# Running maxima in two halves, a copy moved ahead of an exponential, and a new spacing of three kinds of TensorE work in a fused decoder layer

## The diff under test

Three things change. The `tensor_tensor` instructions of the running maxima are each split in two, one per key tile of the pair, and each half waits for the half of the same tile one step before. ScalarE copies a filled `q` after the first exponential of the block instead of after the second (fills of the first slot only). On TensorE `row(1)` stands ahead of two of the four `before_max` groups that preceded it, and of a block's 34 value matmuls 15, 10 and 9 stand before `max_columns`, between it and `row`, and after `row`, where there were 20, 8 and 6.

```diff
                 for j in range(PAIRS):
                     exps(g, j)
-                    if j in (1, 3):
-                        for what, n, i, _ in FILLS[g][(FIRST, SECOND)[j // 2]]:
+                    if j in (0, 3):
+                        for what, n, i, _ in FILLS[g][(FIRST, SECOND)[j // 3]]:
                             if what == "q":
                                 high_q(n, i)
...
-                chain.wait()
-                if j < PAIRS - 1:
-                    chain.mark(nc.vector.tensor_tensor(now, new, now, ALU.max))
-                else:
+                if j == PAIRS - 1:
                     at_least(dve, cols_ready, g - APART)
-                    nc.vector.tensor_tensor(tops[:, :, 0:width], new, now, ALU.max).then_inc(tops_done, 1)
+                for i in range(2):
+
+                    dve.wait_ge(vchain, chain.count - (1 - i if j == PAIRS - 1 else 1))
+                    if j < PAIRS - 1:
+                        chain.mark(nc.vector.tensor_tensor(now[:, i, :], new[:, i, :], now[:, i, :], ALU.max))
+                    else:
+                        nc.vector.tensor_tensor(tops[:, i, 0:width], new[:, i, :], now[:, i, :], ALU.max).then_inc(tops_done, 1)
...
-                pe.wait_ge(tops_done, g - APART + 1)
+                pe.wait_ge(tops_done, 2 * (g - APART + 1))
...
-            for j in range(2, PAIRS):
-                before_max(1, j)
+            before_max(1, 2)
+            before_max(1, 3)
             row(1)
+            before_max(1, 4)
+            before_max(1, 5)
             for g in range(1, LASTB):
                 terms(g)
-                values(g - 1, range(0, 20))
+                values(g - 1, range(0, 15))
                 max_columns(g + 1)
-                values(g - 1, range(20, 28))
+                values(g - 1, range(15, 25))
                 row(g + 1)
-                values(g - 1, range(28, len(UNITS)))
+                values(g - 1, range(25, len(UNITS)))
```

## The computation

```python
def cross(x, context, Wq, Wk, Wv, Wo, bo):         # x: 100 queries, context: 1444 keys, 16 heads of 64
    q, k, v = heads(x @ Wq), heads(context @ Wk), heads(context @ Wv)
    attn = softmax(einsum('bqhd,bkhd->bhqk', q, k) / 8, axis=-1)
    return einsum('bhqk,bkhd->bqhd', attn, v).reshape(...) @ Wo + bo

x = x + self_attention(layernorm(x), wq, wk, wv)   # rotary positions, causal
x = x + cross(layernorm(x), ctx_768, Wq, Wk, Wv, Wo, bo)
x = x + ternary_ffn(layernorm(x), ternary_weight, bias, act_scale)
```

## The kernel as it stood

| what | value |
| --- | --- |
| time, median of 3 runs | 162.06 us (161.78 to 162.06) |
| the profiled execution's own time | 161.83 us |
| its span on the slowest core | 160.1 us (cores 159.3 to 160.1) |
| PE busy / share of the ending chain | 96% / 86% |
| DVE, ACT, POOL busy | 56%, 65%, 73% |
| granted clock of TensorE | 0.999 to 1.0 on every core |
| one exponential of a pair (L642) | 555 ns mean |
| one `tensor_tensor` of a pair (L892): 128x468, 128x400 | 646 ns, 576 ns |
| 20 value matmuls (L1254) in the chain | 2.15 to 2.21 us |

### Profiler output for the unedited kernel

The page is one execution under the profiler, slowest core; times in us unless marked ns, Lnnn a source line. Parts: engine busy times, 40 slices in busy tenths (PEclk is TensorE's granted clock), DMA queues, the critical chain, the costliest instruction groups (busy, mean ns, idle before and its releaser), DMA issues.

```text
span 160.1 us, 3566 instructions; the slowest of 8 cores (159.3 to 160.1 us)
## 1 busy us (share of the span) xinstructions
PE 153.6 (96%) x1354; PEld 144.5 (90%) x1354; DVE 90.4 (56%) x198; ACT 104.8 (65%) x199; POOL 116.5 (73%) x97
## 2 busy tenths in 40 slices
PE   8997998999999999999999999999999999999994
PEld 5675988989999999999989999998999989998973
DVE  2578881663758255371834648274653665648653
ACT  4515587978959688774948779393944737768410
POOL 2547776899899999969998695939999199790001
PEclk9999999999999999999999999999999999999999
DMA  5999505000000000000000001415500000000000
GB/s 102 255 227 307 138 17 147 4 0 2 0 4 2 0 4 0 0 4 0 0 0 4 0 0 53 110 43 186 128 0 0 4 0 0 0 4 13 0 4 13
DMA packets 5578, 7.10 MB, mean 44 GB/s; under 512 B 1218, under 2 KB 4506, under 8 KB 5562
## 3 DMA queue, kind: packets, MB, share of 16 engines
q1 hardware_dynamic: 5562, 6.88, 16.1%
HBM read 5.36 MB, written 0.11 MB: 34 GB/s over the span
## 4 chain that ended last, share of the span: by engine, by line
PE 86%; DVE 8%; issue 2%; ACT 1%; POOL 0%; DVEq 0%; POOLq 0%
PE banks L1167 35%; PE banks L1254 26%; PE banks L1119 6%; PE banks L1215 4%; DVE runs L892 4%; PE banks L1044 4%; PE banks L1091 2%; PE banks L1159 2%; DVE tops L895 2%; PE banks L1080 2%; PE banks L1226 2%; PE banks L1022 1%; PE banks L1055 1%; DVE runs L888 1%; ACT q_hi L633 0%
## 5 line engine op out<-in xcount | busy, mean ns | idle before, releaser
L498 POOL TENSOR_TENSOR pr_lo<-full,pr_hi 128x936 fp32r<-128x936 f32 (+5 forms) x39 | 78.0, 2015 | 15.1 <-ACT pr_hi L650 13.6
L642 ACT ACTIVATE full<-banks 128x468 f32<-128x468 f32 (+2 forms) x84 | 41.8, 555 | 11.8 <-PE banks L1167 11.1
L650 ACT ACTIVATE pr_hi<-full 128x936 fp32r<-128x936 f32 (+2 forms) x42 | 38.0, 978 | 0.1
L1167 PE MATMUL banks<-q_hi,cT_hi 96*128 96x234 f32 (+2 forms) x168 | 32.8, 277 | 0.0
L1167 PE MATMUL banks<-q_lo,cT_hi 96*128 96x234 f32 (+2 forms) x168 | 32.5, 275 | 0.0
L1167 PE MATMUL banks<-q_hi,cT_lo 97*128 97x234 f32 (+2 forms) x168 | 29.7, 286 | 0.4 <-ACT q_hi L633 0.4
L1254 PE MATMUL banks<-pr_hi,cN_hi 128*97 128x234 f32 (+2 forms) x168 | 27.1, 270 | 0.0
L1167 PEld LDWEIGHTS banks<-q_hi,cT_hi 96*128 96x128 f32 x168 | 25.6, 192 | 0.4 <-ACT full L642 0.4
L1254 PE MATMUL banks<-pr_hi,cN_lo 128*96 128x234 f32 (+2 forms) x154 | 25.8, 272 | 0.0
L1167 PEld LDWEIGHTS banks<-q_lo,cT_hi 96*128 96x128 f32 x168 | 25.5, 192 | 0.0
L892 DVE TENSOR_TENSOR runs<-banks,runs 128x468 f32<-128x468 f32 (+2 forms) x36 | 23.0, 638 | 3.5
(11 more groups left out here) (145 smaller groups left out, 181.1 us busy)
## 6 DMA issues: line engine op xcount, KB each, us to landing
cN_raw<-in_ctx SPq DMA_DIRECT2D x2, 528.0 KB
wqk<-in_wqk SPq DMA_DIRECT2D x2, 448.0 KB, 6.4
wvo<-in_wvo SPq DMA_DIRECT2D x2, 448.0 KB, 9.4
cT_raw<-in_ctxT SPq DMA_DIRECT2D x1, 576.0 KB, 4.4
cT_raw<-in_ctxT SPq DMA_DIRECT2D x1, 384.0 KB, 8.6
G_st<-G SPq DMA_DIRECT2D x2, 192.0 KB, 4.3
wqk<-o_sb SPq DMA_DIRECT2D x2, 150.0 KB, 2.4
wvo<-rrow SPq DMA_DIRECT2D x2, 150.0 KB, 3.9
```

What stands on the lines that cost most here:

```text
L498: nc.gpsimd.tensor_tensor(out=pr_lo[:, i % LOW_RING, 0:each, 0:width], in0=full[:, i % FULL_RING, 0:each, 0:width], in1=pr_hi[:, i % RING, ...
L642: nc.scalar.activation(full[:, i % FULL_RING, two_of, 0:width], scores_at[:, j, :, 0:width], ACT.Exp, scale=float(DH) ** -0.5).then_inc(ex ...
L650: nc.scalar.activation(pr_hi[:, i % RING, :, 0:width], full[:, i % FULL_RING, :, 0:width], ACT.Copy).then_inc(hi_done, 1)
L1167: mm = nc.tensor.matmul(scores_at[:, j, i, 0:width], keys[b][0:keys_rows, a * P:(a + 1) * P], queries[b][0:keys_rows, at:at + width], star ...
```

## On the chip

Faster: a run takes 1.8% less time than it did.

The changed kernel takes 159.06 us (median of 4 runs, 158.89 to 159.18) against 161.93 us before (161.78 to 162.06): ratio 0.9822, 95% interval 0.9805 to 0.9839, so 2.9 us or 1.8% faster. The profiled execution took 159.01 us, its slowest core spans 157.2 us (cores 156.5 to 157.2), and the granted clock is 0.999 to 1.0 on every core, as before: the difference is not a matter of the clock.

The account below looks back on a forecast made before the run. The prediction took TensorE to bound the kernel (96% busy at full clock), so only its standstills could go. Its terms, -1.6 + 0.4 - 0.4 = -1.6 us, gave 160.4 us, with a range of 159.5 to 162.0.

Parts of the forecast that it names:

- the later row: On TensorE, each block's row moved behind more value matmuls: claimed to gain nothing more, 0 us.
- the four blocks with a q fill first (5, 6, 8 and 9) lose their wait for `tops`: At max_columns: the earlier copy starts the reduces about 0.65 us earlier, saving 4 x 0.4 = 1.6 us.
- blocks 1, 2 and 11 wait longer at the earlier transposes: At max_columns: their DVE is late for other reasons, so asking five matmuls sooner costs 0.4 us back.
- the row of block 1 ahead of eight matmuls: Row(1) on TensorE: eight matmuls behind it hide ScalarE's 0.36 us copy, saving 0.4 us.
- A half was to cost 0.32 us from start to start: Running maxima on VectorE: 0.32 us per half, so a pair takes 0.64 us in place of 0.74.
- The danger named: Halves don't overlap, cost 0.41 us each; tops about 0.3 us later, every block waits half a microsecond: 164.5 us.
- block 7 "keeps about 0.1 us": At block 7's transposes: about 0.1 us of slack remains after asking five matmuls sooner takes 0.54 us.
- 0.51 us to spare before the change: Block 7 before the change: tops done at 90.19, 0.51 us ahead of need.
- `tops` come 0.25 to 0.3 us earlier: End of the maxima on VectorE: with pairs at 0.64 us, the last ending 0.08 us later, tops comes 0.25 to 0.3 us earlier.

## Review

### Why the prediction missed: the waits for the maxima came out about as forecast, the later row was wrongly put at nothing

The forecast was 160.4 us with a range of 159.5 to 162.0; the measured 159.06 us lies below it, a gain of 2.87 us where 1.6 us was expected. A block is here one of the twelve passes of TensorE's main loop.

**Main cause of the measured outcome.** The running maxima in halves. Put alone into the kernel before, they took it from 162.09 to 159.68 us; taken alone out of the changed kernel, they left it at 163.58 us, slower than before (162.12 us). TensorE used to stand still before the transposes of the block's maxima (`tops`) in seven of twelve blocks. The halves bring VectorE's result earlier by shortening the maxima (2.88 to 2.54 us) and by letting the first of them start before the second reduce is done (0.19 us earlier where the reduces run without a gap between them). The row of block 1 ahead of eight matmuls adds the other clear part: with it put back, 159.72 us against 159.06 us.

The forecast was a sum of four terms. Beside each stands what it comes to, worked out from TensorE's timelines (us):

| term | forecast | from the traces |
| --- | --- | --- |
| the four blocks with a q fill first (5, 6, 8 and 9) lose their wait for `tops` | -1.6 | -1.46 |
| blocks 1, 2 and 11 wait longer at the earlier transposes | +0.4 | +0.37 |
| the later row | 0 | -1.09 |
| the row of block 1 ahead of eight matmuls | -0.4 | -0.63 |
| sum | -1.6 | -2.81 |

**Step that failed, the largest: "the later row gains nothing more".** The row of each block's maxima moved from behind eight values after the transposes to behind ten, and the forecast put this at nothing. It gained about 1.1 us over the twelve blocks. The row needs `neg_cols` from VectorE. In the kernel before it started 0.05 to 0.06 us behind the end of `neg_cols` in all twelve blocks, as it does with the old spacing of the values put back alone: TensorE was always there first. With ten values in front, it starts 0.21 to 0.24 us behind it in eleven blocks, and the standstill is gone. That is 0.67 us over the nine blocks that don't wait for `tops` in the changed kernel (0.07 to 0.08 us each). Blocks 1, 2 and 11 gained 0.42 us by it, some 0.3 us of it in block 1, where ten values of 200 columns now pass in the 0.95 us that eight and a standstill took. No wait is listed for the row, but rows for it were there: before, row and next term took 0.18 and 0.26 us of the chain in block 7, and after 0.12 and 0.22 us. I read stretches as free because the profile named no releaser.

**Step that failed: the row of block 1, "0.4 us".** The two traces show 0.63 us before the first values; with the row put back the kernel took 0.66 us more by the medians, 0.52 us by the ratios. I priced ScalarE's copy (0.36 us); but from the start of the row's matmuls to the term that needs it 0.73 us went by, 0.32 us of it ahead of the copy and 0.06 us behind it, and the term's two matmuls ran 0.08 us longer after the standstill.

**What held.** The four blocks with a q fill were to lose their wait, 1.6 us in all: with everything in place but the new spacing they are 1.46 us shorter, and the earlier copy alone took 1.47 us off them and the kernel to 160.72 us. Blocks 1, 2 and 11 were to wait 0.4 us longer: from the first value to the group behind the transposes they took 2.73, 2.71 and 2.97 us, and now 2.39, 2.40 and 2.43 us, where five values fewer would have taken 0.48, 0.54 and 0.54 us off. That leaves 0.37 us of longer waits. They are still 0.05 us shorter as a whole (14.38 to 14.33 us), because the row gave 0.42 us back. A half was to cost 0.32 us from start to start; the trace has 0.31 us (six in 1.86 us). The danger named, that every block waits at the earlier transposes if `tops` isn't early enough, is real: with whole maxima eleven of twelve lose 0.3 to 0.5 us.

**What held by luck: block 7 "keeps about 0.1 us".** It keeps 0.08 us, but by two errors that cancel. The forecast gave it 0.51 us to spare before the change; on the timeline the transposes start at 90.54, 0.35 us after `tops` ends, and 0.14 us of that pass in the blocks that wait, too, so 0.2 us was to spare. And the forecast let `tops` come 0.25 to 0.3 us earlier, from the lengths of the halves alone, while it came 0.33 us earlier in block 2, 0.41 us in block 7 and 0.55 us in block 11, measured from the first value. What was left out is the wait ahead of the first maximum. A whole `tensor_tensor` waited for the last marked instruction on VectorE, that is for the second reduce, and in block 11 for a `bn_stats` that happened to stand between and which ended 0.11 us before it started. The half waits for the instruction before the last, and can overlap the last one. Had the halves given only what was forecast, 0.2 + 0.3 us would not have covered the 0.54 us of the five values, and the blocks counted as free would have waited.

**Why the parts are less than they seem.** Copy alone gained 1.37 us and halves alone 2.41 us, but with the row and both of them at the old spacing the kernel stood at 159.15 us, just the half microsecond of block 1's row better than halves alone. Copy and halves clear the same wait in the blocks with a q fill. Beside the halves the copy pays only once TensorE asks for the maxima five matmuls earlier: there, with the copy put back, the kernel took 160.72 us. The new spacing, in turn, is worth nothing beside the halves in the sum: with it alone put back the kernel took 159.15 us against 159.06 us, since nine blocks took 0.68 us more at the row and blocks 1, 2 and 11 took 0.78 us less.

The Trainium skill, on the page "Perfetto Trace Analysis", section "Optimizing Scalar/DVE Operations", says that where an engine isn't saturated but causes bubbles on another, breaking its instructions up may let work finish sooner. This case agrees: VectorE was 56% busy, and 48 more instructions on it, alone, took 2.4 us off the kernel.

### What to carry to other kernels

Compare, block by block, when the result is there with when the bounding engine reaches it; a part that moves a result which is already in time gains nothing, and two parts that clear one wait don't add. In a chain of dependent instructions on one engine, look at the gap between them as well as at their length: two interleaved chains of half the width hide the gap, and each waits only for what it needs. Before a stretch is called free, check it against the same number of matmuls elsewhere, and look at the distance from the end of what it needs to its start: the standstills of about 0.06 us at the row had no releaser in the profile, but the same 0.05 us from `neg_cols` to the row in every block gave them away, and twelve of them count. When time to spare is read off a trace, take off what the handover costs where something does wait, here 0.14 us.

### What the runs showed of the hardware

- Dependent whole maxima start 0.74 us apart at a length of 0.65 us, a gap of 0.09 us. Halves of 0.39 us each start 0.31 us apart: though every one carries a semaphore wait, it starts 0.08 us before its predecessor ends when the wait is already met. It isn't the width: in block 1 of the kernel before, a whole maximum behind `q_lo`, whose wait was met by then, also started 0.08 us before `q_lo` ended (31.14 against 30.66 + 0.56). So a pair costs 0.62 us, and more instructions took less time. The Trainium skill, on the page "VectorE: DVE Perf Modes", advises for chained operations, in the section "Rules for kernel authors", to minimize their count and not the semaphores; for dependent chains on 128x468 operands the runs here show the contrary, and the measurement decides.
- A standstill of TensorE costs more than itself: in all eight kernels the four transposes took 0.39 to 0.42 us to the next group in every block that didn't wait for `tops`, and 0.46 to 0.48 us in every one that did, whether the wait was 0.05 us or 0.8 us. They start 0.14 to 0.16 us behind the end of `tops` where TensorE waits for it.
- The row's two matmuls start 0.05 to 0.07 us behind the end of `neg_cols` where TensorE waits for it, and the profile lists no wait there.
